# A CIN tower: low weights by PSUM copies, and a new order of the first loads

## The edit

ScalarE copies the back half of the first layer's weights to PSUM, and VectorE's fold reads it there. After its first loads, ScalarE copies the high weights in five pieces of 512 columns to five PSUM banks that are free then, and VectorE subtracts piece by piece, reading one operand from PSUM. TensorE waits for the low weights behind its warm-up products. On SyncE's queue the rows of tile 1 are loaded ahead of window 2 of tile 0, and window 0 of tile 1 ahead of the stores of tile 2.

```diff
+        w_copies = [y[0], y[1], y[2], h[1], h[2]]
+
+        def pieces(weights, n):
+
+            many = len(SPLITS) // len(w_copies)
+            return weights[:, many * n:many * n + many, :, :].rearrange("p k c n -> p (k c n)")
@@ sync
             load_windows(0, 0)
             load_windows(0, 1)
             store_x(1)
+            load_pairs(1)
             load_windows(0, 2)
-            load_pairs(1)
             load_windows(0, 3)
+            load_windows(1, 0)
             store_x(2)
             load_pairs(2)
-            for k in range(LOADS):
+            for k in range(1, LOADS):
                 load_windows(1, k)
@@ scalar
             act.wait_ge(s_weights, 16 * 6)
+            act.activation(z_psum[:, 0, :], stage_back.rearrange("p k n -> p (k n)"), ACT.Copy).then_inc(s_w_back, 1)
             act.activation(w_hi[:, :, :, :], stage[:, :, :, :], ACT.Copy).then_inc(s_w_hi, 1)
@@
             load_others(act, 0, 0)
+            act.wait_ge(s_w_hi, 2)
+            for n, copy in enumerate(w_copies):
+                act.activation(copy[:, :], pieces(w_hi[:, :, :, :], n).bitcast(F32), ACT.Copy).then_inc(s_w_copy, 1)
@@ vector
-            dve.tensor_tensor(folded, folded, stage_back, ALU.add).then_inc(s_w_ready, 1)
+            dve.wait_ge(s_w_back, 1)
+            dve.tensor_tensor(folded, folded, z_psum[:, 0, :].rearrange("p (k n) -> p k n", n=P),
+                              ALU.add).then_inc(s_w_ready, 1)
             dve.wait_ge(s_w_hi, 2)
-            dve.tensor_tensor(w_lo[:, :, :, :], stage[:, :, :, :], w_hi[:, :, :, :].bitcast(F32),
-                              ALU.subtract).then_inc(s_w_ready, 1)
             dve.tensor_scalar(stage_rest[:, 1, :], w_rest[:, :].bitcast(F32), bias[:, 3:4], None,
                               ALU.mult).then_inc(s_w_ready, 1)
-            dve.wait_ge(s_w_ready, 3)
+            dve.wait_ge(s_w_ready, 2)
             dve.scalar_tensor_tensor(w_rest[:, :], stage_rest[:, 0, :], bias[:, 4:5], stage_rest[:, 1, :],
                                      ALU.mult, ALU.add).then_inc(s_w_ready, 1)
-            dve.wait_ge(s_w_ready, 4)
+            for n, copy in enumerate(w_copies):
+                dve.wait_ge(s_w_copy, n + 1)
+                dve.tensor_tensor(pieces(w_lo[:, :, :, :], n), pieces(stage, n), copy[:, :],
+                                  ALU.subtract).then_inc(s_w_lo, 1)
+            dve.wait_ge(s_w_lo, len(w_copies))
@@ tensor
-            pe.wait_ge(s_w_ready, 4)
+            pe.wait_ge(s_w_ready, 3)
             pe.wait_ge(s_dense_weights, 16 * 7)
             pe.wait_ge(s_xx, 64)
             warm_up(WARM_PRODUCTS)
+            pe.wait_ge(s_w_lo, len(w_copies))
```

More of the change, by code:

```diff
@@ L234, in cin_tower @@
         s_w_hi = sem("s_w_hi")
+        s_w_back = sem("s_w_back")
+        s_w_copy = sem("s_w_copy")
+        s_w_lo = sem("s_w_lo")
         s_w_ready = sem("s_w_ready")
```

## The program it belongs to

```python
e = jnp.stack([tbl_f[ids[:, f]] for f in range(32)], axis=1)   # (512, 32, 16)
x0 = h = e
for i in range(3):                     # 128 outputs per layer
    z = (x0[:, :, None, :] * h[:, None, :, :]).reshape(B, F * G, E)
    y = relu(einsum('oc,bce->boe', W[i], z) + b[i])
    # layers 0 and 1: the first 64 rows of y are kept, the last 64 are the next h
    # layer 2: all 128 rows are kept
z = sum(concat(kept), axis=2)          # (512, 256)
h = concat([z, dense_ctx])             # (512, 272)
y = relu(relu(h @ W_top1 + b_top1) @ W_top2 + b_top2) @ W_top3
```

## Baseline

| | |
|---|---|
| median of 3 runs | 516.28 us (513.92 to 517.63) |
| the profiled execution | 518.59 us, span 516.8 us |
| busy PE, DVE, POOL, ACT | 481.0, 438.8, 404.6, 260.1 us |
| DMA moved | 102.86 MB, mean 199 GB/s |
| an ordinary gather instruction on POOL at the start | 0.94 us |
| the gather on POOL at 12.90 us, during the fold of L544 | 1.30 us |

### Profiler output for the unedited kernel

The page is one execution under the profiler, slowest core; times in us unless marked ns, Lnnn a source line. Parts: engine busy times, 40 slices in busy tenths (PEclk is TensorE's granted clock), DMA queues, the critical chain, the costliest instruction groups (busy, mean ns, idle before and its releaser), DMA issues.

```text
span 516.8 us, 5149 instructions
## 1 busy us (share of the span) xinstructions
PE 481.0 (93%) x1678; PEld 304.0 (59%) x1678; DVE 438.8 (85%) x412; ACT 260.1 (50%) x316; POOL 404.6 (78%) x241
## 2 busy tenths in 40 slices
PE   0488899999999999999999999999999999999996
PEld 0144365655665666566666666566666667566664
DVE  0378798989899898989898998989899997987981
ACT  1142546455645637555556636555555636555441
POOL 5878498998989898988989898888989673746650
PEclk9998999999999999999999999999999999999998
DMA  7678967756656575747656565746656464350000
GB/s 277 196 288 258 397 216 278 240 224 216 224 162 239 181 249 191 266 186 233 245 153 225 173 241 192 264 187 230 221 160 252 177 228 163 126 200 0 1 1 0
DMA packets 35757, 102.86 MB, mean 199 GB/s; under 512 B 6001, under 2 KB 18545, under 8 KB 27410
## 3 DMA queue, kind: packets, MB, share of 16 engines
q1 hardware_dynamic: 31138, 100.78, 54.0%
q0 software_dynamic: 4096, 1.06, 2.6%
q10 hardware_dynamic: 496, 0.69, 0.4%
HBM read 97.26 MB, written 5.24 MB: 198 GB/s over the span
## 4 chain that ended last, share of the span: by engine, by line
PE 67%; POOL 3%; DVE 1%; ACT 1%; issue 1%; DVEq 0%; ACTq 0%
PE y L593 31%; PE y L605 11%; PE y L586 11%; PE y L587 10%; POOL zl L387 2%; DVE z L496 1%; PE top L644 1%; PE top L622 1%; POOL xg L380 1%; PE top L638 1%; PE top L619 1%; PE y L611 0%; ACT zh L410 0%; PE y L650 0%; PE h L650 0%
## 5 line engine op out<-in xcount | busy, mean ns | idle before, releaser
L387 POOL TENSOR_TENSOR zl<-z,zh 128x1024 fp32r<-128x1024 f32 x108 | 258.4, 2397 | 69.3 <-ACT zh L410 68.1
L496 DVE TENSOR_TENSOR z<-xb,h 128x1024 f32<-128x1024 f32 x209 | 247.1, 1215 | 5.9 <-ACT h L433 3.4
L593 PE MATMUL y<-z,w_whole 128*128 128x512 f32 x512 | 239.5, 595 | 4.6 <-DVE z L496 3.8
L410 ACT ACTIVATE zh<-z 128x1024 fp32r<-128x1024 f32 x113 | 119.6, 1058 | 141.0 <-DVE z L496 135.2
L380 POOL DMA_INDIRECT xg<-in_table,idx x128 | 145.5, 1137 | 26.6 <-issue 24.7
L593 PEld LDWEIGHTS y<-z,w_whole 128*128 128x128 f32 x512 | 96.3, 190 | 84.8 <-issue 70.8
L586 PE MATMUL y<-zh,w_hi 128*128 128x512 f32 x320 | 133.0, 416 | 4.3 <-ACT zh L410 4.3
L605 PE MATMUL y<-zl,w_hi 128*128 128x512 f32 x320 | 130.0, 496 | 3.2 <-POOL zl L387 3.2
L587 PE MATMUL y<-zh,w_lo 128*128 128x512 f32 x320 | 125.4, 392 | 0.0
L605 PEld LDWEIGHTS y<-zl,w_hi 128*128 128x128 f32 x320 | 60.4, 190 | 49.6 <-issue 37.9
L511 DVE TENSOR_TENSOR zl<-z_psum,zh 128x1024 fp32r<-128x1024 f32 x47 | 57.5, 1224 | 31.2 <-ACT zh L410 31.0
(11 more groups left out here) (48 smaller groups left out, 133.7 us busy)
## 6 DMA issues: line engine op xcount, KB each, us to landing
xb<-xx SPq DMA_DIRECT2D x64, 1024.0 KB, 5.2
xs<-xx SPq DMA_DIRECT2D x31, 512.0 KB, 5.4
xy<-xx SPq DMA_DIRECT2D x32, 256.0 KB, 4.5
xx<-xg SPq DMA_DIRECT2D x31, 128.0 KB
xg<-in_table,idx POOLq DMA_INDIRECT x128, 4.0
z<-in_w_split SPq DMA_DIRECT2D x1, 1280.0 KB, 6.7
wt<-in_wt SPq DMA_DIRECT2D x2, 512.0 KB
xx<-xg SPq DMA_DIRECT2D x31, 32.0 KB
```

What stands on the lines that cost most here:

```text
L387: pool.tensor_tensor(zl_of(layer, t, g), z_of(layer, t, g), zh_of(layer, t, g).bitcast(F32), ALU.subtract).then_inc(s_zl_pool, 1)
L410: act.activation(zh_of(layer, t, g), z_of(layer, t, g), ACT.Copy).then_inc(s_zh, 1)
L496: dve.tensor_tensor(z_of(layer, t, g), many, one.unsqueeze(1).broadcast_to([P, GC, N]), ALU.mult).then_inc(s_z, 1)
L593: step = pe.matmul(acc, w_whole[:, n, j, :], zs[:, j, :], start=opens and j == 0, stop=ends and j == GC - 1)
```

## A guess before measuring

After the first 61 us TensorE bounds the kernel (busy 93% of the span), so only an earlier entry into its dense stream gains: 516.3 - 3.0 = 513.3 us, range 510.3 to 516.0.

## Timing with the edit

Run time stayed within half a per cent, up by 0.41%.

The changed kernel takes 518.99 us (median of 11 runs, 518.22 to 521.67) against 517.08 us before (11 runs, 513.92 to 519.29). The ratio is 1.0041, with a 95% interval of 1.0022 to 1.0059: slower by 1.1 to 3.1 us, where 3.0 us less was forecast.

A forecast was written before the change was run, and what follows sets the result against it.

The forecast's parts named there:

- The step that failed: SyncE's queue: third tile's rows issued only 0.8 us earlier, landing near 52.6 us, behind 3 MB of windows.
- its 3 us: Start of the second tile's layer 1: VectorE about 55.8 instead of 58.70 us, TensorE about 58.2 instead of 61.16.
- The second tile's wait: VectorE's 2.27 us wait for the second tile's rows at 40.90 us goes, through earlier gathers and no 1 MB ahead.
- The low weights: Front: a PSUM operand saves 2.0 us on a gather, 0.36 on the fold; second tile's store about 3 us earlier.
- The window: VectorE's 2.02 us wait at 58.70 us is for the window load; loading it before the third tile's stores removes it.
- the way to slower: Extra 1 MB makes third tile's rows 2.6 us later, at 56.2; products end at 59.3, 517 us; chance of slower 0.05.

## Afterwards

### Why the prediction was wrong

**The cause.** The change made the kernel slower by 0.41% mainly because it loaded the second tile's rows ahead of window 2, a load of 1 MB for the first tile. That swap alone, on the kernel before, gave 519.56 us against 517.37, ratio 1.0032 (1.0007 to 1.0057); added to the low weights it took the ratio from 0.9993 to 1.0025, and with a window behind the third tile's stores from 0.9946 to 0.9996. The other move of a load, the second tile's window 0 ahead of the third tile's stores, raised the ratio by 0.0010 alone and by 0.0016 on top of the rest, neither clear of noise. The second tile's rows have to wait until its stores have landed. Window 2 depends on none of this, and its transfer used to fill that time: with the low weights alone the DMA engines moved 302 GB/s between 33 and 35 us, in the changed kernel 14. Put behind the rows, the window was still to be moved ahead of the third tile's stores. In the queue the swap so took back most of what the earlier stores had gained: they went 2.4 us earlier, and the engines then waited 2.0. (The kernel before, with its later stores, moved 131 GB/s between 33 and 35 us.) With an independent window behind both sets of stores, and the low weights of the change, the kernel took 514.81 us, ratio 0.9946 (0.9923 to 0.9969): the same transfers, in another order, at 347 GB/s instead of 294 between 28 and 62 us.

**The step that failed.** The prediction took the third tile's rows to be issued 0.8 us earlier, at about 46.8 us, and to land near 52.6; its 3 us hung on this. They were issued at 50.63, 3.0 us later than before, their first product started at 56.09 instead of 53.59, and the second tile's layer 1 at 60.01, where 55.8 was forecast. The prediction counted the 3 MB of windows ahead of the third tile's stores, but put at nothing the time in which the queue had nothing to move. The second tile's stores were issued by 31.25 us and its rows at 33.28: 2.0 us of waiting, and no window behind the stores. At some 400 GB/s (the kernel before moved 411 between 55 and 60 us) this is, as an estimate, 0.8 MB that had to be moved later. Each part alone, on the kernel before, moved the issue of the third tile's rows from 47.63 us to 46.33 (low weights), 49.92 (window 0) and 48.62 (the swap). So the swap, which was counted as a gain, cost 1.0 us there, and of the about 3 us that the low weights were to give the second tile's stores only 1.3 reached the rows. The three add up to 2.0 of the 3.0 us; the rest is not explained.

The Trainium skill states, on the page "DMA: Bandwidth & Descriptors", section "Anatomy of one DMA — SWDGE (gpsimd) path", that most of the about 2 us fixed cost of a transfer is the receipt of the last write, worst for a target in HBM, and that a semaphore wait is made by the issuing sequencer before dispatch. The section is on the path from GpSimd, these stores go by SyncE's queue; the waits here agree in size, 2.0 us in the changed kernel and 1.3 to 3.2 us in the others that have no window behind the second tile's stores.

**The second tile's wait.** The prediction had the wait of 2.27 us for the second tile's rows vanish. It shrank to 1.49 us, and a new wait of 0.69 us for window 2 came behind it. Moving a load ahead in a full queue moved the wait to the load that was passed. With the swap alone the two waits were 1.18 and 1.50 us.

**The low weights.** This step was right in mechanism and mis-sized in time. The gather that had taken 2.94 us beside a subtraction with two SBUF operands took 0.94, the second tile's stores went at 29.17 us instead of 31.62 (2.4 us earlier, where about 3 was forecast), and the subtractions ended at 23.41 us, near the forecast 23.5. But alone this part gave 516.53 us against 517.02, ratio 0.9993 (0.9977 to 1.0010). Its stores landed earlier into a queue that still stood nearly empty behind the third tile's stores (143 GB/s between 45 and 51 us, 145 in the kernel before).

The Trainium skill states, on the page "SBUF — State Buffer", section "SBUF: two separate sides", that VectorE with two SBUF inputs and a GpSimd operation that reads SBUF lock each other out of a shared port pair for a whole instruction. The two gathers, which read their indices from SBUF, agree with this: 2.94 us beside a subtraction with two SBUF inputs, 0.94 beside none.

**The window.** The prediction's reading of the 2.02 us wait before the second tile's layer 1, put down to TensorE in the profile, was right: it was the window's load, and with the window loaded earlier it was gone. The prediction also named the way to slower: 1 MB more ahead of the third tile's stores, the rows' first product 2.6 us later, at 56.2 us, and 517 us. The window move alone did make these rows late, by 2.3 us to their issue and 1.6 to their first product (55.20 us). But the window was then there at once: layer 1 started only 0.55 us later, at 59.25, and the ratio was 1.0010 (0.9993 to 1.0027), which can't be told from no loss. That the rows' product of the whole change started at 56.09 us, next to the 56.2, is in part luck, since the low weights' 1.3 us and the swap's 1.0 nearly cancel there. Taking the window move back out of the change left 1.0025. Its place is what matters: one place later, behind the third tile's stores, the changed kernel took 516.42 us, ratio 0.9996 (0.9981 to 1.0011), instead of 1.0041.

**What stays open.** How the 0.41% divide between the rows' place and the window's place is known only roughly: the intervals of 1.0025 and 1.0041 overlap, and those of the two moves alone do too. In the one profiled execution of each, the first tile's layer-2 relu came at 89.79 us before, 90.33 with the window move alone and 90.44 with the swap alone, which puts the two closer together than the ratios do. No run undid the swap alone in the changed kernel. The rate of the DMA engines was read from one execution of each kernel as well, and at 293 to 310 GB/s its order does not settle the order of the times.

### What to carry to other kernels

When a load waits for a store through DRAM, put a load that depends on neither between the two: the engines then work while the store lands, and the waiting load lost nothing that shows (from the second tile's last store to the issue of its rows 1.8 to 2.7 us in the four kernels with a window between, 1.3 to 3.2 in the four without). A load that is wanted sooner gains little from a place ahead if it must wait there anyway: with the low weights and a window behind the third tile's stores, VectorE started on the second tile's rows at 39.46 us with the rows ahead of window 2 and at 39.58 behind it. And whatever stands ahead of the next tile's stores delays that tile's rows. To judge such an order, look at the DMA engines' rate by stretches: one at 14 GB/s in a front that elsewhere runs at 358 (36 to 46 us) is the place to look. The rate alone does not decide, since it does not say whether what was moved is what is waited for; a fixed mark in the schedule, as the relu of a tile, does.

### What the hardware showed that was not expected

While TensorE waited 3.62 us for the third tile's products, and behind that, its granted clock was 0.59 of full between 55 and 60 us and 0.72 between 60 and 65, which means that it stood for a part of the time at 1.2 instead of 2.4 GHz. Eight products took 6.31 us there; in the kernel before with only the second tile's rows put ahead of window 2, eight took 3.79 at a granted clock of 1.00. No cost of it shows in the end: TensorE started the following full products at 64.54 us, 2.38 us later than before, but by 91 us the delay was 1.3 us, as VectorE's had been at 60 us. With the low weights alone the clock fell too, to 0.66 between 60 and 65 us, and the first tile's layer-2 relu still came at 89.30 us, 0.5 us ahead of the kernel before.
